# Decoder layer on one core: self-attention from token differences, cross-attention keys first on TensorE

### What is the reference?

```python
# x: (2, 256, 128), so t = 2 tokens, b = 256, 16 heads of D = 8
qkv = jnp.einsum('tbe,fe->tbf', query, in_proj_weight) + in_proj_bias
q, k, v = jnp.split(qkv, 3, axis=-1)
rel_k = rel_pos_keys[clip(r[None, :] - r[:, None], -16, 16) + 16][:, :, :D]
scores = einsum('btd,bsd->bts', q * D ** -0.5, k) + einsum('btd,tsd->bts', q * D ** -0.5, rel_k)
attn = einsum('bts,bsd->btd', softmax(scores), v)          # (256 * 16 heads, 2, 8)
x = layernorm(x + attn @ out_w.T + out_b)
# cross-attention: 256 queries x 512 keys per batch, 16 heads, masked, softmax
x = layernorm(x + xattn(x, ctx, ctx, mask))
# 8 experts, two of them per token by a router, and a shared expert
x = layernorm(x + ffn(x))
```

### What does the change do?

The two scores of a query are replaced by their difference: TensorE multiplies the queries with the key weights applied to the difference xd of the two tokens, and the value is that of the first token plus a probability times the value difference. The biases enter as one-row matmuls or in ScalarE's activations, and the residual of the first token enters the output projection's bank as a product with the identity. The context's key products are issued ahead of the second token's queries and key differences. The first four heads' queries are split ahead of the other twelve, which go to GpSimd; the swapped mask is made by DMA and no longer by ScalarE; the loads are cut and ordered anew, some of them on ScalarE's queue.

```diff
-            sp.dma_start(xw[:, 0:PROJ_W + P], x_t_w[:, 0:PROJ_W + P]).then_inc(in_xw, 16)
-            sp.dma_start(xw[:, PROJ_W + P:], x_t_w[:, PROJ_W + P:]).then_inc(in_x_rest, 16)
-            sp.dma_start(row[:, 0:ROW["out_b"][0]], rows[:, 0:ROW["out_b"][0]]).then_inc(in_bias, 16)
+            sp.dma_start(row[0:1, 0:ROW["bv"][0]], rows[0:1, 0:ROW["bv"][0]]).then_inc(in_bias, 16)
+            sp.dma_start(xw[:, PROJ_W:], x_t_w[:, PROJ_W:]).then_inc(in_xt, 16)
+            sp.dma_start(xw[:, 0:2 * P], x_t_w[:, 0:2 * P]).then_inc(in_w, 16)
+            sp.dma_start(xw[:, 3 * P:PROJ_W], x_t_w[:, 3 * P:PROJ_W]).then_inc(in_wv, 16)
             sp.dma_start(cw[:, :], ctx_w).then_inc(in_cw, 16)
-            sp.dma_start(col[:, :], cols).then_inc(in_col, 16)
-            sp.dma_start(xtok[:, :, :], x_tok).then_inc(in_x, 16)
-            sp.dma_start(row[:, ROW["out_b"][0]:], rows[:, ROW["out_b"][0]:]).then_inc(in_row, 16)
+            sp.dma_start(col[:, 0:2 * P], cols[:, 0:2 * P]).then_inc(in_col, 16)
             sp.dma_start(msk[:, :, :], mask).then_inc(in_mask, 16)
...
+            def swap_mask(half):
+                sp.wait_ge(mbias_ready, 2)
+                sp.wait_ge(mt_taken, half + 1)
+                for s in range(2):
+                    into, source = slice(TROWS * s, TROWS * (s + 1)), slice(TROWS * (1 - s), TROWS * (2 - s))
+                    sp.dma_start(mbias_s[into, 2 * half:2 * half + 2, :], mbias_t[source, 2 * half:2 * half + 2, :])\
+                        .then_inc(ms_ready[half], 16)
+
             for b in range(B):
+                swap_mask(b)
...
+            def mask_bias(half):
+                keys = slice(half * SK // 2, (half + 1) * SK // 2)
+                pool.tensor_scalar(mbias[:, :, keys], msk[:, :, keys], 0.0, NEG, ALU.is_equal, ALU.mult)\
+                    .then_inc(mbias_ready, 1)
+
             pool.wait_ge(in_mask, 16)
-            pool.tensor_scalar(mbias[:, :, :], msk[:, :, :], 0.0, NEG, ALU.is_equal, ALU.mult)\
-                .then_inc(mbias_ready, 1)
+            mask_bias(0)
...
+            def split_q0():
+                n = QT * (H - SPLIT) * D
+                source = qf[:, 0, 0:n].rearrange("p (t h d) -> p t h d", t=QT, d=D)
+                rest = qf[:, 1, S - n:S].rearrange("p (t h d) -> p t h d", t=QT, d=D)
+                pool.wait_ge(rest_ready, 1)
+                for c in range(3):
+                    pool.tensor_copy(q_part(c, more_heads), source).then_inc(g_chain, 1)
+                chain[0] += 3
+                pool.wait_ge(g_chain, chain[0])
+                link(pool.tensor_tensor(rest, source, q_part(0, more_heads), ALU.subtract))
+                for c in range(3, 5):
+                    pool.tensor_copy(q_part(c, more_heads), rest).then_inc(g_chain, 1)
+                chain[0] += 2
+                pool.wait_ge(g_chain, chain[0])
+                pool.tensor_tensor(q_part(5, more_heads), rest, q_part(3, more_heads), ALU.subtract).then_inc(qx_by_g, 1)
...
+            pool.wait_ge(in_row, 16)
             inv_sqrt(1, 0)
+            mask_bias(1)
+            pool.memset(vx[:, :, :, D:D + 1], 1.0).then_inc(pads, 1)
+            pool.memset(vx[:, :, :, D + 1:VROWS], 0.0).then_inc(pads, 1)
+            split_q0()
             neg_max(0)
...
+            act.wait_ge(in_w, 16)
+            act.dma_start(row[:, ROW["bo"][0]:], rows[:, ROW["bo"][0]:]).then_inc(in_row, 16)
+            act.dma_start(col[:, 2 * P:], cols[:, 2 * P:]).then_inc(in_col_b, 16)
+            act.dma_start(xtok[:, :, :], x_tok[:, QT:NT, :]).then_inc(in_x, 16)
...
+            def take_self(t):
+                act.wait_ge(sq_ready, t + 1)
+                act.activation(sq[:, t, :], self_query(t), ACT.Copy).then_inc(sq_taken, 1)
+
+            take_self(0)
+            self_exp(0)
+            act.wait_ge(in_bk, 16)
+            key_part(0, 0)
+            key_part(0, 1)
+            take_self(1)
+            act.wait_ge(in_vb, 16)
+            act.wait_ge(turn_full, full("att_t0"))
+            act.activation(att_t[:, 0:S], turn[:, 0:S], ACT.Identity, bias=vb_col[:, :]).then_inc(turn_free, 1)
+            key_part(1, 0)
+            key_part(1, 1)
+            self_exp(1)
+            key_part(2, 0)
+            key_part(2, 1)
+            take_context(0)
+            act.wait_ge(kx_base, B)
+            act.wait_ge(pads, 8)
+            take_head(0)
+            take("x1_t0", x1_t[:, 0:S], turn[:, 0:S])
             take_mask(0)
...
+            q0 = bank[4][:, 0:S]
+            act.wait_ge(turn_full, full("q0"))
+            act.activation(q_part(0, first_heads), by_tile(q0, first_heads), ACT.Copy).then_inc(q_high, 1)
+            act.wait_ge(q_high, 1)
+            for c in (1, 2):
+                act.activation(q_part(c, first_heads), q_part(0, first_heads), ACT.Copy).then_inc(qx_by_a, 1)
+            act.wait_ge(q_mid, 1)
+            act.activation(q_part(4, first_heads), q_part(3, first_heads), ACT.Copy).then_inc(qx_by_a, 1)
+            act.activation(qf[:, 0, 0:QT * (H - SPLIT) * D].rearrange("p (t h d) -> p t h d", t=QT, d=D),
+                           by_tile(q0, more_heads), ACT.Copy).then_inc(rest_ready, 1)
+            take_queries(0, bank[6], 1)
+            take_queries(1, bank[2], 1)
+            take_head(1)
+            take_context(1)
             take_mask(1)
...
-            def swap_masks(half):
-                for s in range(2):
-                    into, source = slice(TROWS * s, TROWS * (s + 1)), slice(TROWS * (1 - s), TROWS * (2 - s))
-                    act.activation(mbias_s[into, 2 * half:2 * half + 2, :].rearrange("p k q -> p (k q)"),
-                                   mbias_t[source, 2 * half:2 * half + 2, :].rearrange("p k q -> p (k q)"), ACT.Copy)\
-                        .then_inc(ms_ready, 1)
...
-            pe.wait_ge(in_xw, 16)
-            for t in range(NT):
-                if t == 1:
-                    pe.wait_ge(in_x_rest, 16)
-                pe.matmul(bank[t][:, :], xw[:, PROJ_W + t * P:PROJ_W + (t + 1) * P], xw[:, 0:PROJ_W],
-                          start=True, stop=True).then_inc(qkv_ready, 1)
-
+            def self_bias(dst, t, k):
+                pe.matmul(dst, one[0:1, :], bias_t[0:1, t, k, :].unsqueeze(1).broadcast_to([1, QT, P]),
+                          start=True, stop=False, skip_group_check=True)
+
+            def queries(t):
+                for q in range(QT):
+                    at_ = PROJ_W + (QT * t + q) * P
+                    mm = pe.matmul(self_query(t)[:, q * P:(q + 1) * P], xw[:, at_:at_ + P], xw[:, 0:P],
+                                   start=False, stop=True, skip_group_check=True)
+                mm.then_inc(sq_ready, 1)
+
+            def key_gaps(t):
+                for q in range(QT):
+                    mm = pe.matmul(self_key(t)[:, q * P:(q + 1) * P], xd[:, q * P:(q + 1) * P], xw[:, P:2 * P],
+                                   start=False, stop=True, skip_group_check=True)
+                mm.then_inc(sk_ready, 1)
+
+            pe.wait_ge(pads, 1)
+            pe.wait_ge(bias_ready, 1)
+            self_bias(self_query(0), 0, 0)
+            pe.wait_ge(bias_ready, 3)
+            self_bias(self_key(0), 0, 1)
+            pe.wait_ge(in_xt, 16)
+            pe.wait_ge(in_w, 16)
+            queries(0)
+            pe.wait_ge(xd_ready, 1)
+            key_gaps(0)
+            pe.wait_ge(in_wv, 16)
+            for k in range(2):
+                for q in range(QT):
+                    lhs = xd[:, q * P:(q + 1) * P] if k else xw[:, PROJ_W + q * P:PROJ_W + (q + 1) * P]
+                    mm = pe.matmul(bank[2][:, k * S + q * P:k * S + (q + 1) * P], lhs, xw[:, 3 * P:PROJ_W],
+                                   start=True, stop=True)
+            mm.then_inc(vv_ready, 1)
             pe.wait_ge(in_cw, 16)
             for b in range(B):
                 pe.matmul(bank[4 + b][:, :], cw[:, B * SK:B * SK + P], cw[:, b * SK:(b + 1) * SK],
                           start=True, stop=False, skip_group_check=True).then_inc(kt_ready, 1)
 
+            pe.wait_ge(bias_ready, 4)
+            self_bias(self_query(1), 1, 0)
+            queries(1)
+            pe.wait_ge(sq_taken, 1)
+            self_bias(self_key(1), 1, 1)
+            key_gaps(1)
+
...
+            def mask_tiles(half):
+                pe.wait_ge(mbias_ready, half + 1)
+                for k in range(2):
+                    for q in range(QT):
+                        kt = 2 * half + k
+                        mm = pe.transpose(bank[5][:, (k * QT + q) * P:(k * QT + q + 1) * P],
+                                          mbias[:, q, kt * P:(kt + 1) * P], ident)
+                mm.then_inc(mt_ready, 1)
+
+            def head_rows(a):
+                for j in range(3):
+                    mm = pe.matmul(bank[(0, 3)[a]][:, :], sel[:, j, a, :], k16[:, j, 0:SK], start=(j == 0), stop=(j == 2))
...
+            pe.wait_ge(in_col, 16)
+            bias_row(bank[3], "out_b")
+            for q in range(QT):
```

(173 more changed lines are left out.)

129 lines of the change are left out of this document (59 added, 70 removed).

### Where does the old version spend its time?

One profiled execution on the slowest core, in us unless ns is written; L12 is line 12 of the kernel. 1 busy time (PEld: TensorE's weight loads), 2 busy tenths in 40 slices (PEclk: granted clock), 3 DMA queues, 4 the chain that ended last, 5 costly groups with the idle time before them and its releaser, 6 DMA issues.

```text
span 154.3 us, 3470 instructions
## 1 busy us (share of the span) xinstructions
PE 141.7 (92%) x1148; PEld 88.9 (58%) x1148; DVE 119.3 (77%) x336; ACT 109.4 (71%) x218; POOL 53.3 (35%) x95
## 2 busy tenths in 40 slices
PE   5998998998998999999999889999999999999960
PEld 5445585542433333333333346989888888899940
DVE  5598875999867788879699526687996887778684
ACT  3116597468677688778867896878888988999700
POOL 8059010122597786849594910021000000000201
PEclk9999999999999999999999999999999999999996
DMA  5880334580203145252521000062006100000002
GB/s 138 246 325 0 127 130 124 164 225 2 72 2 85 57 100 151 81 144 72 142 73 63 4 0 4 4 201 78 0 2 227 45 0 0 4 0 0 4 0 68
DMA packets 7203, 12.21 MB, mean 79 GB/s; under 512 B 825, under 2 KB 2962, under 8 KB 7186
## 3 DMA queue, kind: packets, MB, share of 16 engines
q1 hardware_dynamic: 7042, 11.93, 25.7%
q10 hardware_dynamic: 144, 0.07, 0.1%
HBM read 10.93 MB, written 1.06 MB: 78 GB/s over the span
## 4 chain that ended last, share of the span: by engine, by line
PE 59%; DVE 13%; issue 11%; POOL 9%; ACT 4%; DMA 2%; POOLq 1%; DVEq 0%; ACTq 0%
PE bank L949 16%; PE bank L977 14%; PE bank L838 6%; DVE region_j L1179 5%; PE bank L711 4%; PE bank L820 3%; PE bank L826 3%; PE bank L800 2%; POOL split L418 2%; PE bank L682 2%; DMA region_x<-x_t_w 2%; PE bank L702 2%; POOL qx L427 2%; PE bank L695 2%; POOL qx L426 1%
## 5 line engine op out<-in xcount | busy, mean ns | idle before, releaser
L1179 DVE CUSTOM_DVE_ANT_0 region_j<-bank,mbias 128x512 bf16<-128x512 f32 x64 | 41.5, 688 | 9.7 <-PE bank L800 9.0
L600 ACT ACTIVATE region_p<-bank 128x512 f32<-128x512 f32 x64 | 34.9, 600 | 13.9 <-PE bank L826 13.6
L949 PE MATMUL bank<-x_parts,split 128*128 128x256 f32 (+1 forms) x156 | 31.9, 329 | 0.6 <-DVE region_x L1188 0.6
L977 PE MATMUL bank<-h_parts,split 128*128 128x256 f32 (+1 forms) x156 | 31.0, 326 | 0.0
L949 PEld LDWEIGHTS bank<-x_parts,split 128*128 128x128 f32 x156 | 23.7, 189 | 4.3 <-issue 0.8
L977 PEld LDWEIGHTS bank<-h_parts,split 128*128 128x128 f32 x156 | 23.8, 189 | 2.8 <-issue 0.3
L402 POOL TENSOR_TENSOR rstd<-vare,row 128x2 f32<-128x2 f32 x6 | 5.0, 826 | 57.8 <-DVE vare L1125 57.7
L418 POOL TENSOR_TENSOR split<-raw,split 128x512 fp32r<-128x512 f32 x18 | 22.9, 1278 | 0.4 <-ACT split L503 0.2
L838 PE MATMUL bank<-region_p,vx 128*16 128x256 f32 x256 | 19.2, 384 | 0.0
L520 ACT ACTIVATE region_m<-bank,col 128x256 f32<-128x256 f32 (+1 forms) x26 | 13.6, 554 | 4.6 <-PE bank L949 4.6
L1334 DVE TENSOR_TENSOR h_parts<-region_p,h_parts 128x512 fp32r<-128x512 f32 x18 | 12.4, 691 | 5.4 <-ACT h_parts L530 4.9
(11 more groups left out here) (158 smaller groups left out, 212.2 us busy)
## 6 DMA issues: line engine op xcount, KB each, us to landing
raw<-w SPq DMA_DIRECT2D x18, 256.0 KB, 2.7
region_p<-weights SPq DMA_DIRECT2D x8, 256.0 KB, 3.8
heads<-region_p SPq DMA_DIRECT2D x1, 768.0 KB, 3.2
kx<-heads SPq DMA_DIRECT2D x12, 64.0 KB
region_p<-ctx_w SPq DMA_DIRECT2D x1, 640.0 KB, 6.5
kx<-heads SPq DMA_DIRECT2D x12, 48.0 KB
region_m<-mask SPq DMA_DIRECT2D x1, 512.0 KB, 7.7
region_x<-x_t_w SPq DMA_DIRECT2D x1, 320.0 KB, 3.1
```

The lines of the kernel that those rows point to most:

```text
L600: act.activation(pt[:, (2 * r + s) % (2 * GH), 512 * j:512 * j + 512], a_bank(("T", r, j, s))[:, :], ACT.Exp, scale=HEAD_SCALE).then_inc(a ...
L949: mm = pe.matmul(bank[s % 4][:, cols], lhs[2 * o][:, w], rhs[:, b:b + n, :].rearrange("p b n -> p (b n)"), start=(k == 0), stop=(k == 2))
L977: mm = pe.matmul(down_bank(g)[:, 0:width], lhs[2 * o + 1][:, (hc + i) * P:(hc + i + 1) * P], rhs[:, s % SLOTS, i * width:(i + 1) * width], ...
L1179: dve.tensor_tensor_reduce(junk[:, n % 4, :], v_bank(("S", r, q, s))[:, :], mbias[:, q, :], 1.0, LOWEST, ALU.add, ALU.max, rowmax[:, 2 * b ...
```

### How long did it take before?

| | |
| --- | --- |
| median time (three runs) | 155.38 us (155.31 to 155.88) |
| profiled execution: its time, its span | 156.21 us, 154.3 us |
| PE busy | 141.7 us (92%) |
| DVE busy | 119.3 us (77%) |
| ACT busy | 109.4 us (71%) |
| POOL busy | 53.3 us (35%) |
| granted TensorE clock, mean | 0.991 |

### What was expected?

The prediction took a serial chain ahead of the cross-attention loop as the bound, with TensorE nearly full behind it: 155.4 - 4.4 (earlier first score product) + 0.4 (waits for rows and weights) = 151.4 us, range 149.6 to 153.4 us.

### Did it help?

Change in run time: +3.3%.

The change made the kernel slower: 160.79 us (160.49 to 161.81) against 155.63 us (155.31 to 156.62) for the kernel before beside it, a ratio of 1.0332 with a 95% interval of 1.0265 to 1.0399, so about 5.2 us. The profiled execution took 161.81 us, its span is 160.0 us (154.3 before), and its mean granted clock 0.962 (0.991 before). PE is busy for 143.8 us (141.7 before), DVE for 113.9 (119.3), ACT for 106.9 (109.4) and POOL for 57.6 (53.3): VectorE did lose work, and that is not what set the time. A median counts every execution, a ratio only those in the faster of the two states in which executions fall, so the two can differ a little. The profiled execution is the slowest of the four; the other three took 160.49 to 160.86 us at mean granted clocks of 0.975 to 0.984.

The account below looks back on a forecast made before the run.

Parts of the forecast that it names:

- VectorE's first token: Ahead of the cross-attention loop: without four 512-wide evictions (2.68 us) and about half its products, values at about 9.5 us, 6 us earlier.
- About 2.5 us of it would be given back on TensorE and ScalarE: Before the first transpose and transposed norm: context's keys, second token's products and key parts ahead give back 2.5 us.
- Splitting four heads instead of sixteen and dropping the residual's addition: On the way to the first score product: these two savings return about 1 us.
- the term of 4.4 us sooner: Ahead of the cross-attention loop: first score product starts at about 20.6 us instead of 25.04 us.
- The key rows would come hardly earlier: Loop's key row loads: sixteen issues take 5.52 us from 20.58 us, behind two mask transfers, with a few us to spare before.
- 0.4 us stood for both: At the loop and behind it: 0.4 us added for waiting on key rows and for expert weights whose loads keep their start.
- The strongest way to the other side: At the loop's start: key rows, held by mask transfers and GpSimd's longer list, 5 us late; no earlier start, 155.8 us.

### Why was the prediction wrong?

I had forecast 151.4 us, because the chain up to the first score product would end 4.4 us sooner; the change made the kernel slower, 160.79 us against 155.63 us.

The main cause: the loads that the cross-attention loop waits for are issued later, one behind the other on one queue. The key rows (the keys' bfloat16 parts, stored to memory and loaded back in the loop's layout) go out from 26.85 us instead of 20.58 us, the first expert weights at 37.08 us instead of 28.93 us. TensorE stood 2.51 us for the rows, and from some 0.5 us into that wait its granted clock was 0.50, until about 42 us; by 46 us the loop was 5.7 us behind, as much as the whole span. When the key parts were put first in TensorE's and ScalarE's lists and the key rows and then the weights first in the queue, the rest of the change left as it is, the kernel took 156.97 us against 156.16 us: the ratio fell from 1.0332 to 1.0046.

The 6.3 us by which the rows' loads are late have three parts in the trace. The last key part, and with it the store of the keys, comes 3.06 us later (20.38 against 17.32 us). The store lands 5.2 us after its issue instead of 3.2 us, 2.0 us more. The two transfers that make the swapped mask, new on this queue, hold it for another 1.2 us (25.64 to 26.85 us). The last two are not separate prices: in a kernel that adds only filler products to TensorE's wait, and has the same lists up to there, the store landed after 3.3 us, and the rows still went out only at 27.15 us, since the mask transfers waited for ScalarE's mask tiles until 24.92 us and held the queue for 2.2 us. The first part is worth most: with only the order on TensorE and ScalarE changed, so that the keys come first, the kernel took 157.96 us, a ratio of 1.0111. What the order of the queue adds to that (1.0111 to 1.0046) is shown by the waits in the traces and lies within the intervals of the times.

Point by point:

- VectorE's first token would be done at about 9.5 us, 6 us sooner. Right in kind, mis-sized: it was done at 12.43 us, 3.3 us sooner. Its inputs were late, not its work long. TensorE waited 1.7 us for the one-row biases that VectorE prepares, and the four records of one-row bias products took 2.10 us before the first query product at 7.02 us.
- About 2.5 us of it would be given back on TensorE and ScalarE. This is the step that failed. The values lay ready at 12.43 us and were transposed at 16.95 us, 4.5 us later, where the kernel before took 0.15 us, and 1.1 us after the transpose of the kernel before (15.89 us). I put TensorE's bill too low: halving the columns did not shorten its list. The first token's products took 5.81 us (2.10 + 1.15 + 0.85 + 1.71), as long as all projections of both tokens before (5.87 us), and the second token's added 2.52 us, the residual's row and product 1.26 us.
- Splitting four heads instead of sixteen and dropping the residual's addition would return about 1 us. It returned nothing: from the transpose to the first score product it took 9.32 us, and 9.15 us before. The split did get shorter, 3.64 us instead of 4.37 us from the transposed norm to the score. The way to that norm got 0.9 us longer; the norm lay ready at 21.40 us and was transposed at 22.63 us, behind mask tiles and filler products in TensorE's list. So the term of 4.4 us sooner came out as 1.2 us later (26.27 against 25.04 us).
- The key rows would come hardly earlier, with a few us to spare, and the weights' loads would keep their old start; 0.4 us stood for both. This term failed too: between the loop's first and its sixth mask product 4.85 us were lost. The spare time was there, and 6.3 us of delay used it up. The rests of the keys' first part, which ScalarE's second key part needs, were made only from 16.52 us, behind the same list of TensorE, and that part stands in ScalarE's list behind the copy of the late transpose (17.43 us), for which ScalarE stood idle 2.9 us. And the 5.52 us for sixteen issues were only those of a view that ended at 26 us: the kernel before issues 24 loads of rows in 8.31 us, and the weights right behind them at 28.93 us, so weights behind late rows could not keep their start.
- The strongest way to the other side was named rightly, the key rows some 5 us late, and priced too low, at 155.8 us. I took a late load to cancel the gain. It did more: the loop's start was already 0.86 us later, the wait came on top, the clock fell in it, and the weights behind the rows were a second gate. With the first batch's rows loaded from another tensor, without a wait, the kernel still took 159.1 us: the loop began 1.50 us behind, and ScalarE then stood 1.69 us for the weights.
- The loss of the clock was not forecast at all. In the trace the granted clock fell to 0.50, the 1.2 GHz level, some 0.5 us after TensorE had begun to wait, and rose again only at about 42 us. The Trainium skill tells the same of a matmul kernel that waits for its DMA between bursts ("TensorE: Matmul & The Clock Gate", section "HAM oscillation — how this bites in real kernels"): the clock falls in the wait and the products behind it start slow. This trace agrees: the clock is 0.50 from 32 us on, and the first scores behind the wait took 0.61 us where the scores at 26.27 us took 0.39 us at 1.00. It is a follower here, not the cause: with nine filler products in the wait to keep it up the kernel took 160.12 us, a difference within the intervals; with sixteen of them, from the loop's second to its fifth mask product it took about 1.5 us less at 1.00 than at 0.50, and how much of that reaches the end stays open.

### What carries over to other kernels?

Ask of each engine's list, in order, what stands ahead of the thing that the next stage waits for: fewer operations on one engine (VectorE) can lengthen another's list (TensorE) and delay an unrelated chain (the keys' way through memory) that had only a few us to spare. The queue that issues the loads was such a list here too: a transfer with a late condition put ahead of loads holds all of them, and the load that is last in it is the next gate once the first is mended. Size a gain by the last of several waits at the stage's door, not by the one that the change shortens.

### What did the runs show of the hardware?

One store of 768 KB, in the same pieces, landed 3.2 us after its issue in the kernel before and 5.2 us in the changed one, but 3.3 us in a kernel that differs from the changed one only by sixteen filler products behind the store. DMA queues of the changed kernel from 20.5 to 23.1 us (packets, MB, share of 16 engines), and behind them those of that kernel from 21 to 24.9 us, with the store's KB and us to landing:

```profile
q1 hardware_dynamic: 121, 0.74, 70.8%
q8 instruction: 1, 0.02, 3.9%
```

```profile
q1 hardware_dynamic: 144, 0.79, 49.3%
...
heads<-region_p SPq DMA_DIRECT2D x1, 768.0 KB, 3.3
```

In the profiles with 5.1 to 5.3 us (the changed kernel, the one with the key parts first, the one with the weights sooner) one instruction packet of 0.02 MB lies in the store's stretch; in those with 3.2 and 3.3 us (the kernel before, the one with sixteen fillers) there is none, nor in the one with the rows from another tensor, 4.0 us, whose next loads were right behind the store. Its 3.9% of 16 engines in 2.6 us are 1.6 us of one engine (0.039 x 16 x 2.6), and behind it seven packets of the store came one at a time until 25 us, at 17 GB/s. It looks as if one DMA engine was held by the fetch; no run varied that by itself. The Trainium skill ("Runtime: NRT & Kernel Launch", Instruction fetch mechanics) says that the sequencers fetch their instructions by a DMA queue and that this is mostly hidden; here a store with such a packet in its stretch landed some 2 us later, and that the packet is the cause is not shown.

The second surprise is the first products' speed. The same four records of query products, in the changed kernel's timeline:

```profile
7.02 1.22 PE L774 MATMUL bank<-region_x 128*128 128x128 f32 x4
...
13.44 0.71 PE L774 MATMUL bank<-region_x 128*128 128x128 f32 x4
```

They took 1.22 us at 7.0 us, behind a gap of 1.7 us in TensorE's work, and 0.71 us at 13.4 us, though the granted clock reads 1.00 in both stretches. The gap is not needed for it: the first projections of the kernel before start slow as well, with weight loads every 0.85 us up to 7.47 us and every 0.43 us from 8.30 us on. Nor does the slow stretch always last as long: the context's key products right behind it took 2.29 us in the changed kernel and 3.20 us in the one with sixteen fillers, with the same list ahead of them, and all that followed was 0.9 us later there (the store at 21.29 us instead of 20.38 us). The cause was not tried.
